# A masked attention layer: GpSimd makes the edge biases, VectorE the low halves of the probabilities

**Profiler page.** The page is one execution under the profiler, slowest core; times in us unless marked ns, Lnnn a source line. Parts: engine busy times, 40 slices in busy tenths (PEclk is TensorE's granted clock), DMA queues, the critical chain, the costliest instruction groups (busy, mean ns, idle before and its releaser), DMA issues.

```text
span 732.5 us, 12426 instructions
## 1 busy us (share of the span) xinstructions
PE 724.6 (99%) x4038; PEld 399.7 (55%) x4038; DVE 280.6 (38%) x646; ACT 474.2 (65%) x621; POOL 283.0 (39%) x152
## 2 busy tenths in 40 slices
PE   8999999999999999999999999999999999999998
PEld 6776555555455555555555554555555555555456
DVE  4886342233433223333322334322233332223551
ACT  4886948666657775566686666577665667866660
POOL 1562624433334443234444333344432344443320
PEclk9999999999999999999999999999999999999999
DMA  7212979466766665467764666666655677666593
GB/s 247 84 65 40 181 156 174 112 133 144 144 143 142 130 134 128 111 143 158 158 117 111 136 135 141 148 133 134 134 129 115 143 158 153 113 116 138 105 177 70
DMA packets 289241, 97.61 MB, mean 133 GB/s; under 512 B 272064, under 2 KB 285120, under 8 KB 289216
## 3 DMA queue, kind: packets, MB, share of 16 engines
q1 hardware_dynamic: 288944, 97.03, 63.2%
q10 hardware_dynamic: 272, 0.26, 0.1%
HBM read 25.95 MB, written 4.19 MB: 41 GB/s over the span
## 4 chain that ended last, share of the span: by engine, by line
PE 94%; DVE 2%; ACT 2%; POOL 1%; issue 1%; DVEq 0%; POOLq 0%
PE score_ps L900 42%; PE acc_ps L949 29%; PE acc_ps L950 15%; PE g_ps L893 2%; PE acc_ps L930 1%; PE score_ps L910 1%; PE score_ps L974 1%; POOL vv L388 1%; POOL edge_bias L376 1%; ACT pT L430 1%; PE acc_ps L947 0%; PE acc_ps L946 0%; DVE score L657 0%; DVE stats L598 0%; DVE vv L639 0%
## 5 line engine op out<-in xcount | busy, mean ns | idle before, releaser
L382 POOL TENSOR_TENSOR p_lo<-score,p_hi 128x1024 f16<-128x1024 f32 x120 | 256.0, 2134 | 377.8 <-ACT p_hi L494 377.1
L949 PE MATMUL acc_ps<-vv,pT 128*128 128x512 f16 x992 | 324.0, 379 | 0.0
L487 ACT ACTIVATE score<-score,exp_bias,a_norm 128x1024 f32<-128x1024 f32 x128 | 157.4, 1230 | 188.2 <-DVE exp_bias L683 185.8
L950 PE MATMUL acc_ps<-vv,pT 128*128 128x256 f16 x1024 | 279.1, 273 | 0.0
L949 PEld LDWEIGHTS acc_ps<-vv,pT 128*128 128x128 f16 x992 | 97.1, 98 | 117.1
L657 DVE CUSTOM_DVE_ANT_0 score<-score_ps,edge_bias 128x1024 f32<-128x1024 f32 (+1 forms) x32 | 38.1, 1190 | 299.8 <-PE score_ps L900 231.1
L657 DVE CUSTOM_DVE_ANT_0 score<-score_ps,edge_bias,row_max 128x1024 f32<-128x1024 f32 (+1 forms) x104 | 125.7, 1211 | 62.4 <-PE score_ps L900 51.8
L900 PE MATMUL score_ps<-hT_hi,gT_hi 128*128 128x512 f16 x480 | 142.8, 379 | 0.1
L900 PE MATMUL score_ps<-hT_hi,gT_lo 128*128 128x512 f16 x480 | 142.8, 379 | 0.0
L900 PE MATMUL score_ps<-hT_lo,gT_hi 128*128 128x512 f16 x480 | 142.8, 379 | 0.0
L494 ACT ACTIVATE p_hi<-score 128x1024 f16<-128x1024 f32 x128 | 135.3, 1057 | 11.5 <-ACT score L487 8.9
(11 more groups left out here) (104 smaller groups left out, 355.5 us busy)
## 6 DMA issues: line engine op xcount, KB each, us to landing
edges<-in_adjT SPq DMA_DIRECT2D x32, 512.0 KB, 3.6
x_res<-in_x SPq DMA_DIRECT2D x32, 128.0 KB, 2.1
out<-y SPq DMA_DIRECT2D x32, 128.0 KB, 2.1
pT<-in_x SPq DMA_DIRECT2D x7, 512.0 KB, 7.5
pT<-p_hi SPq DMA_TRANSPOSE x128, 3.3
pT<-p_lo SPq DMA_TRANSPOSE x128, 3.3
pT<-in_x SPq DMA_DIRECT2D x2, 256.0 KB, 4.2
p_hi<-in_Wk ACTq DMA_DIRECT2D x1, 256.0 KB, 3.7
```

The source lines that it names most:

```text
L382: pool.tensor_tensor(piece(p_lo, g), piece(score(i, par), g), piece(p_hi, g), ALU.subtract).then_inc(lo_ready, 1)
L487: act.activation(piece(score(i, par), g), piece(score(i, par), g), ACT.Exp, bias=exp_bias[:, par:par + 1], scale=a_norm[:, 0:1], accum_out ...
L949: pe.matmul(acc(par), pT[:, par, 0, c, :], vv[:, c, :], start=(c == 0), stop=False)
L950: last = pe.matmul(acc(par)[:, 0:D], pT[:, par, 1, c, :], vv[:, c, 0:D], start=False, stop=(c == CHUNKS - 1))
```

**Starting point.**

| what | before |
| --- | --- |
| time, median of 3 runs | 734.06 us |
| the profiled execution, its own time | 734.28 us |
| its span in the trace | 732.5 us |
| TensorE (PE) busy | 724.6 us, 99% |
| ScalarE (ACT) busy | 474.2 us, 65% |
| GpSimd (POOL) busy | 283.0 us, 39% |
| VectorE (DVE) busy | 280.6 us, 38% |
| granted TensorE clock | 1.00 |

**Task.**

```python
h = jnp.maximum(_layernorm(x, axis=-1), 0.0)
q = h @ Wq.T; k = h @ Wk.T; v = h @ Wv.T
mask = adj.T
scores = jnp.where(mask, q @ k.T, NEG)
attn = jnp.where(mask, softmax(scores, axis=1), 0.0)
out = x + attn @ v
```

**Change tried.** ScalarE made the edge biases of tiles 4 to 31 (bf16, 0 or a large negative number, from the loaded edges); now GpSimd makes them all. GpSimd made the low halves of tiles 1 to 30, VectorE those of tiles 0 and 31; now VectorE makes them all. In a stage of VectorE's program the four low halves of tile i stand behind the four masks of tile i and its exponent bias, and in stage 2 those of tile 1 and tile 2 stand around the finish of tile 0. GpSimd's stage i makes the four biases of tile i + 1, once the tile i - 1 is masked and the edges are there. Three semaphores for low halves become one, and a constant goes.

```diff
--- before.py
+++ after.py
@@ -107,7 +107,6 @@
         wv_sumsq = sb("wv_sumsq", [P, KC], F32)
         a_sumsq = sb("a_sumsq", [P, 1], F32)
         squares_floor = sb("squares_floor", [P, 1], F32)
-        masked_bias = sb("masked_bias", [P, 1], F32)
         wv_norm = sb("wv_norm", [P, KC], F32)
         inv_wv_norm = sb("inv_wv_norm", [P, KC], F32)
         a_norm = sb("a_norm", [P, 1], F32)
@@ -203,8 +202,6 @@
         exp_ready = sem("exp_ready")
         hi_ready = sem("hi_ready")
         lo_ready = sem("lo_ready")
-        first_lo_ready = sem("first_lo_ready")
-        last_lo_ready = sem("last_lo_ready")
         weighted = sem("weighted")
         sums_ready = sem("sums_ready")
         sums_floored_ready = sem("sums_floored_ready")
@@ -260,12 +257,8 @@
 
         def wait_lo(engine, i, g):
 
-            if is_tile(i, 0):
-                engine.wait_ge(first_lo_ready, g + 1)
-            elif is_last(i):
-                engine.wait_ge(last_lo_ready, g + 1)
-            elif exists(i):
-                engine.wait_ge(lo_ready, PIECES * (i - 1) + g + 1)
+            if exists(i):
+                engine.wait_ge(lo_ready, PIECES * i + g + 1)
 
         def score(i, par):
 
@@ -364,7 +357,6 @@
             pool.memset(ones[:, :], 1.0)
             pool.memset(quarter_eps[:, :], LN_EPS / 4)
             pool.memset(squares_floor[:, :], SQUARES_FLOOR)
-            pool.memset(masked_bias[:, :], MASKED)
             pool.wait_ge(zeroed, 1)
             pool.affine_select(out=ident[:, :], in_=ident[:, :], compare_op=ALU.not_equal, fill=1.0,
                                base=0, pattern=[[-1, P]], channel_multiplier=1).then_inc(consts_ready, 1)
@@ -376,11 +368,13 @@
                 pool.tensor_scalar(piece(edge_bias[i % 2], g), piece(edges[i % 2], g), -MASKED, MASKED,
                                    ALU.mult, ALU.add).then_inc(bias_ready, 1)
 
-            def split_p_lo(i, par, g):
-                pool.wait_ge(hi_ready, PIECES * i + g + 1)
-                wait_reuse(pool, lo_turned[g], 16 * i)
-                pool.tensor_tensor(piece(p_lo, g), piece(score(i, par), g), piece(p_hi, g),
-                                   ALU.subtract).then_inc(lo_ready, 1)
+            def bias_of_tile(i, par):
+
+                pool.wait_ge(edges_loaded, 16 * (i + 1))
+                wait_alone(pool, scores_masked, pieces_masked(i - 1, 0))
+                for g in range(PIECES):
+                    pool.tensor_scalar(piece(edge_bias[par], g), piece(edges[par], g), -MASKED, MASKED,
+                                       ALU.mult, ALU.add).then_inc(bias_ready, 1)
 
             def split_v_lo(g):
                 pool.wait_ge(v_read, g + 1)
@@ -408,11 +402,9 @@
                 bias_of(3, g)
 
             def stage(i, r, n):
-                if exists(i) and not is_last(i):
-                    for g in range(PIECES):
-                        split_p_lo(i, r % 2, g)
-
-            stage(1, 1, 0)
+                if exists(i + 1) and not is_tile(i, EARLY):
+                    bias_of_tile(i + 1, 1 - r % 2)
+
             stages(pool, stage)
 
         @block.scalar
@@ -498,14 +490,6 @@
                     exponentials(i, par, g)
                     split_p_hi(i, par, g)
 
-            def bias_of(i, par):
-
-                act.wait_ge(edges_loaded, 16 * (i + 1))
-                act.wait_ge(scores_masked, pieces_masked(i - 1, 0))
-                for g in range(PIECES):
-                    act.activation(piece(edge_bias[par], g), piece(edges[par], g), ACT.Identity,
-                                   bias=masked_bias[:, 0:1], scale=-MASKED).then_inc(bias_ready, 1)
-
             def scale_low_part(i, par):
 
                 act.wait_ge(weighted, PIECES * (i + 1))
@@ -535,8 +519,6 @@
                 if exists(i - 2) and not is_last(i - 2):
                     if not is_tile(i, EARLY):
                         scale_low_part(i - 2, par)
-                if exists(i + 1) and not is_tile(i, EARLY):
-                    bias_of(i + 1, 1 - par)
                 if exists(i):
                     probabilities(i, par, 0, 1)
                     if r == GT - 1 and not is_last(i):
@@ -710,12 +692,12 @@
                 wait_reuse(dve, y_stored, 16 * i)
                 dve.tensor_tensor(y[:, :], attn_scaled[:, :], x_res[:, :], ALU.add).then_inc(y_ready, 1)
 
-            def split_p_lo(i, par, g, ready):
+            def split_p_lo(i, par, g):
 
                 dve.wait_ge(hi_ready, PIECES * i + g + 1)
                 wait_reuse(dve, lo_turned[g], 16 * i)
                 dve.tensor_tensor(piece(p_lo, g), piece(score(i, par), g), piece(p_hi, g),
-                                  ALU.subtract).then_inc(ready, 1)
+                                  ALU.subtract).then_inc(lo_ready, 1)
 
             def finish_last(i, par):
 
@@ -737,7 +719,7 @@
                     bias_for_exp(i, par, PIECES - 1)
                     invert_sums(i - 1, 1 - par)
                     for g in range(PIECES):
-                        split_p_lo(i, par, g, last_lo_ready)
+                        split_p_lo(i, par, g)
                     finish(i - 2, par)
                     return
                 if is_tile(i, TILES + 1):
@@ -745,13 +727,17 @@
                     return
                 if is_tile(i, EARLY):
                     for j in range(PIECES):
-                        split_p_lo(0, 0, j, first_lo_ready)
+                        split_p_lo(0, 0, j)
                         if j == 1:
                             split_late_v_lo(XGROUPS - 1)
                         mask(i, par, j)
                     bias_for_exp(i, par, PIECES - 1)
+                    for g in range(PIECES):
+                        split_p_lo(1, 1, g)
                     invert_sums(0, 0)
                     finish(0, 0)
+                    for g in range(PIECES):
+                        split_p_lo(i, par, g)
                     return
                 if exists(i):
                     mask(i, par, 0)
```

**Predicted.** TensorE was taken to bound the loop, busy 140.00 of 140 us. 734.1 us plus the 8.7 us stop gave 742.8, and 2 us for the clock gave 744.8 us, range 742.0 to 747.5; slower 0.92.

**After the run.** Run time went up by 1.7%.

| what | before | after |
| --- | --- | --- |
| time, median | 733.75 us (4 runs) | 746.25 us (4 runs, 745.09 to 746.68) |
| the profiled execution, its own time | 734.28 us | 746.13 us |
| its span in the trace | 732.5 us | 744.3 us |
| granted TensorE clock, mean | 1.000 | 0.993 |

The ratio to the kernel before is 1.0167, 95% interval 1.0156 to 1.0179: 12.5 us slower by the medians, 11.85 us by the two profiled executions.

The account below looks back on a forecast made before the run.

Parts of the forecast that it names:

- The loop gives nothing: Loop: the 4.25 us of biases per tile that leave ScalarE hold up nothing TensorE waits for, so nothing comes back.
- The low halves fit in the loop: Loop: VectorE's last low half, about 1.2 us, is done near 679.3, ahead of the mask at 680.16.
- The stop at the end: Tile 31, third piece of scores: TensorE stands still from 692.7 to 701.4, 8.7 us, waiting for the first mask.
- slack behind the stop: Behind the end's stop: slack taken for TensorE work absorbs it, time stays 734.1 us; within 0.2% given 0.06.
- The clock: Two pieces behind the end's stop: granted clock falls, three chances in four, put at 2 us; 5.2 us at 1.2 GHz.
- The step that missed: the start: Tile 3's first mask, at 101.51: late by some 0.4 us after four low halves, covered by TensorE's second piece of scores.

**Why the prediction was right, and where it missed.**

**The main cause.** The change made the kernel 12.5 us slower (746.25 against 733.75 us) because VectorE's program now has the four low halves of tile 30 in front of the first mask of tile 31. TensorE computes the scores of tile 31 directly behind those of tile 30 and needs that mask to get a PSUM buffer back for the third piece. The last low half of tile 30 can't be made before ScalarE's last high half of that tile (at 700.17), so TensorE stood still for 8.65 us and then ran for a while at the lower clock, 1.92 us more, together 10.57 of the 11.84 us by which the profiled execution's trace grew. With the low halves of tile 30 put between the masks of tile 31, and all moved work left on the engines to which the change gave it, the kernel took 735.35 us, against 733.59 us of the kernel before beside it.

**The loop gives nothing.** The prediction said that the biases that leave ScalarE bring nothing, since TensorE is busy in all of the loop's time. Right: with the order mended at both ends (at the end as just said; at the start with the sum of tile 0 ahead of the low halves of tile 1, and the finish of tile 0 behind those of tile 2) the kernel took 733.32 us, ratio 0.9999 (0.9990 to 1.0008) to the kernel before, though ScalarE was busy for 68.8 instead of 92.4 us of 140.

**The low halves fit in the loop.** It was forecast that the last low half of a tile ends before the next mask. Right, with 0.76 us of idle time left on VectorE ahead of the mask at 681.43, the one that the prediction looked at. But it looked at one tile: in every fourth tile, as ahead of the mask at 318.06, only 0.14 us was left.

**The stop at the end.** The prediction added the end of the last high half of tile 30, one low half and one mask, and had TensorE stand still for 8.7 us; measured 8.65. Nothing behind it absorbed any of it: the end came later by exactly the losses of TensorE, 11.84 us in the trace. The way that the prediction held most likely to prove it wrong, slack behind the stop that takes it up, didn't exist.

**The clock.** The prediction gave a fall of the granted clock behind the stop three chances in four and 2 us. That it would fall was right. The size was luck in part: the prediction's figures went from nothing to 5.2 us, three quarters of which is 3.9, and no row gave 2. Measured were 1.92 us, and 2.28 us in the trace of the kernel in which only the low halves were moved. The granted clock, 1.00 in the whole trace before, was 0.50 behind the stop and 1.00 again soon after; that is 1.2 of 2.4 GHz, and the two pieces took 7.10 instead of 5.18 us. By stretches of the changed kernel's trace (the clock is the third number from the end):

```profile
702.00:706.00 4.00, 3.38 (x8) 1.19 (x9) 1.86 (x4) 0.00 (x0) 0.00 (x0) 0.50 1.21 196
706.00:710.00 4.00, 4.00 (x19) 1.83 (x18) 1.29 (x2) 0.00 (x0) 0.00 (x0) 0.94 0.01 3
710.00:714.00 4.00, 4.00 (x27) 2.44 (x26) 1.89 (x6) 2.24 (x3) 0.00 (x0) 1.00 0.00 0
```

With 36 needless matmuls in the stop, so that TensorE's useful work started as late as without them, the clock stayed at 1.00, the pieces took 5.19 us and the kernel 744.10 us. So standing still is what lowered it. By the Trainium skill, TensorE: Matmul & The Clock Gate, "What's actually happening", a gate in front of the array halves the clock when TensorE has been idle and activity opens it again; this trace agrees, with matmul pairs of 1.06 us behind the stop and 0.59 later.

**The step that missed: the start.** The prediction had the first mask of tile 3 late by 0.4 us and covered by TensorE's second piece of scores, so it put this term at zero. The mask started 2.17 us later than before (103.68 against 101.51), and 2.47 us later against TensorE's work, as this run's prologue happened to be 0.30 us quicker. The second piece covered 0.9 us of it, and TensorE had to stop for 1.58 us (third piece at 104.96 instead of 103.38), of which 1.27 us show in the trace's end. So the cover was there, and the 0.4 us were wrong. They held only that four low halves, 4.6 us in a row, are longer than the 4.32 us of idle time ahead of the mask. Two things were left out, of 1.5 and 0.8 us:

- The change puts the sum of tile 0 behind the low halves of tile 1 in VectorE's program. ScalarE's first exponential of tile 2 waits for a sum, and with it everything to the finish of tile 0, which is in front of the low halves of tile 2. ScalarE's timeline shows it, before (line 487) and after (line 479):

```profile
83.93 1.06 ACT L494 ACTIVATE p_hi<-score 128x1024 f16<-128x1024 f32 x1
84.89 1.23 ACT L487 ACTIVATE score<-score,exp_bias,a_norm 128x1024 f32<-128x1024 f32 x1
...
83.62 1.06 ACT L486 ACTIVATE p_hi<-score 128x1024 f16<-128x1024 f32 x1
86.09 1.24 ACT L479 ACTIVATE score<-score,exp_bias,a_norm 128x1024 f32<-128x1024 f32 x1 [1.42 <-DVE sums L673]
...
95.36 0.46 ACT L498 ACTIVATE low_part<-acc_ps,inv_sums 128x256 f32<-128x256 f32 x1
```

  From the high half to the exponential it is 2.47 instead of 0.96 us: 1.51 us of delay. The low part of tile 0 started at 94.14 before, 1.22 us earlier, which with the quicker prologue is the same delay.
- GpSimd makes the biases of tile 4 in the same microseconds, and the two engines hinder each other, so that the first low half of tile 2 took 2.05 instead of 1.2 us:

```profile
94.88 4.40 POOL L376 TENSOR_SCALAR edge_bias<-edges 128x1024 bf16<-128x1024 uint8 x4 [27.90 <-DMA edges<-in_adjT]
...
97.23 1.14 DVE L693 TENSOR_TENSOR y<-attn_scaled,x_res 128x256 f32<-128x256 f32 x1
98.30 2.05 DVE L699 TENSOR_TENSOR p_lo<-score,p_hi 128x1024 f16<-128x1024 f32 x1
```

  The finish of tile 0 in front of it was slowed too (`y` 1.14 us), but no more than before the change, when it ran beside one of GpSimd's low halves:

```profile
95.15 1.57 DVE L706 TENSOR_TENSOR attn_scaled<-attn,v_scale_row 128x256 f32<-128x256 f32 x1
```

  With the biases on ScalarE and only the low halves moved, `attn_scaled` and `y` took 0.42 us each and each low half 1.2 us, the stretch from the start of the finish of tile 0 (`attn`, then those two) to the mask was 1.97 us shorter, and the stop at the start was gone. Taking away the delay of the sum alone would leave some 0.1 us of the stop (1.58 - 1.51, an estimate that takes all else as it was; it wasn't tried by itself). In the run with the biases on ScalarE that delay was whole and TensorE still didn't stop, but there the finish of tile 0 was also freed of what had slowed it before the change, so how the stop divides between the two stays open.

With the order mended at both ends, GpSimd's biases still overlap the finish of tile 0 (`y` 1.14 us), but that now stands in front of 3.67 us of idle time, and the stop was gone too. From mending the end alone to mending both, the ratio to the kernel before fell from 1.0021 to 0.9999, 1.6 us, the size of the stop; the two intervals don't touch (1.0010 to 1.0031, 0.9990 to 1.0008).

**The sum.** 8.7 + 2.0 + 0 = 10.7 us were forecast on the earlier median, 734.06, so 744.8 us; the trace has 8.65 + 1.92 + 1.27 = 11.84 us. The time, 746.25, lay in the range of 742.0 to 747.5 us, above its middle mainly for the one term that was put at zero.

**What to carry to other kernels.**

When work moves to an engine that runs in order, look for each place where the new instructions stand ahead of one that the bottleneck waits for; the steady loop may hide it (here by 0.14 us in its tightest tile), while the first and last iterations, where the bottleneck's own order differs, show it whole. Price such a place by the chain: last producer, the moved instruction, the instruction behind it; and if the bottleneck is TensorE, add what the lower clock behind a long stop costs, here some 2 us behind 8.65. Relieving an engine that TensorE doesn't wait for in the loop is worth nothing, here 116 us less ScalarE work for 0.0%.

**What the runs showed of the hardware that was not expected.**

VectorE's low halves, which read two operands in SBUF, and GpSimd's edge biases hold each other up. The low halves took at most 1.23 us with the biases on ScalarE and up to 2.05 us with them on GpSimd; GpSimd's biases took 1.04 us at least, 1.24 in the mean and 2.01 at most. VectorE's masks, which read PSUM and SBUF, never took over 1.29 us. In the changed kernel no mask of 1024 columns runs beside a bias of GpSimd, so it can't show whether they would be slowed; in the kernel before, masks ran beside GpSimd's low halves and took no longer than others:

```profile
692.03 2.13 POOL L382 TENSOR_TENSOR p_lo<-score,p_hi 128x1024 f16<-128x1024 f32 x1 [11.70 <-ACT p_hi L494]
...
693.14 1.28 DVE L657 CUSTOM_DVE_ANT_0 score<-score_ps,edge_bias,row_max 128x1024 f32<-128x1024 f32 x1 [1.39 <-PE score_ps L900]
```

The Trainium skill, SBUF — State Buffer, "SBUF: two separate sides", says that the pair of ports the two engines share is given to one of them for a whole instruction, also against a VectorE operation with two SBUF inputs if GpSimd's reads SBUF, and that the other waits. The trace agrees: the low half that took 0.82 us longer started at 98.30 and GpSimd's last bias ended at 99.28, the next low halves being short again. In the loop this cost nothing (ratio 0.9999 with the order mended at both ends), as TensorE waited for neither engine there.
